# Reordering the first attention of a gated two-layer block: scores, sums, masks, and the width of a stream

### Which function is being tuned?

```python
x = x + tanh(g_xattn[0]) * L0_xattn(layernorm(x), ctx, ...)   # local attention, 8 heads of 8 channels, window 16
x = x + tanh(g_ffn[0])   * L0_ffn(layernorm(x), ...)          # x @ kernel + bias + two low-rank terms
x = x + tanh(g_xattn[1]) * L1_xattn(layernorm(x), ctx, ...)   # 32 query heads, 8 key/value heads, rotary
x = x + tanh(g_ffn[1])   * L1_ffn(layernorm(x), ...)          # top 2 of 4 low-rank experts

# L0_xattn: channels are the 64 rows of a sequence, time runs over the 512 columns
k_win, v_win = windows of 16 columns of k and v               # (B, H, hd, T, W)
dots = einsum('bhdt,bhdtw->bhtw', q, k_win) * hd ** -0.5
out  = einsum('bhtw,bhdtw->bhdt', softmax(dots), v_win)

# L0_ffn: per sequence, gate picks one of 16 adapters
A_eff = einsum('bn,nri->bri', gate, lora_A);  B_eff = einsum('bn,nor->bor', gate, lora_B)
out = x @ kernel + bias + (x @ A_eff.T) @ B_eff.T + (x @ A_shared.T) @ B_shared.T
```

### What does the change do?

Five moves in the first layer, none of which changes what is computed:

- TensorE's first scores come ahead of the value product and of the masks of the second half; the second scores come ahead of the turning of the values, and ScalarE's copies of the turned values move behind its first exponentials.
- VectorE's first three sums over layer b go ahead of the first join and between the two joins, into a buffer of the scores; the fourth goes behind the sums over layer a.
- VectorE's two operations on the mask go behind the centring of the norm that follows the feed-forward.
- One step of the second half of the feed-forward goes ahead of the turning of the sums over layer a.
- The product of attention weights and values streams 128 columns for each 32x32 tile in place of 64; the upper 64 columns are written to a part of the bank that nothing reads.

In the second attention ScalarE also keeps one group of queries in another order.

```diff
-        b_sum = PT0[:, CHUNKS - 1].rearrange("p m n -> p (m n)")
+        b_sum = S0[:, 0].rearrange("p n k -> p (n k)")
...
-            keep_values(0)
-            keep_values(1)
             exp0(0)
             exp0(1)
+            keep_values(0)
             exp0(2)
+            keep_values(1)
             keep_turned0(0)
...
             for g in range(GROUPS):
+                if g == 1:
+                    keep_q(g + 2)
                 keep_turned1(g)
-                if g + 2 < GROUPS:
+                if g == 1:
+                    keep_qT(g + 1)
+                elif g + 2 < GROUPS:
                     keep_q(g + 2)
...
-                if g + 2 < GROUPS:
+                if 0 < g and g + 2 < GROUPS:
                     keep_qT(g + 2)
...
+            dve.wait_ge(s["pt0"], 1)
+            mix(b_sum, "b_sum", ("lora_b", 0), 0)
             join0(0)
+            for c in (1, 2):
+                mix(b_sum, "b_sum", ("lora_b", 0), c)
             join0(1)
...
-            for c in range(LORA_CHUNKS):
-                mix(b_sum, "b_sum", ("lora_b", 0), c)
+            mix(b_sum, "b_sum", ("lora_b", 0), LORA_CHUNKS - 1)
...
-            dve.wait_ge(s["mask_in"], 32)
-            flat = cap[:].rearrange("p b k -> p (b k)")
-            dve.tensor_scalar(flat, flat, 0.0, -HUGE, ALU.not_equal, ALU.mult).then_inc(s["capped"], 1)
-            dve.wait_ge(s["capped"], 1)
-            dve.tensor_scalar(flat, flat, -MASKED, None, ALU.add).then_inc(s["capped"], 1)
-            dve.wait_ge(s["capped"], 2)
...
             norms[2].center(dve, xn[:], x[:])
+            dve.wait_ge(s["mask_in"], 32)
+            flat = cap[:].rearrange("p b k -> p (b k)")
+            dve.tensor_scalar(flat, flat, 0.0, -HUGE, ALU.not_equal, ALU.mult).then_inc(s["capped"], 1)
+            dve.wait_ge(s["capped"], 1)
+            dve.tensor_scalar(flat, flat, -MASKED, None, ALU.add).then_inc(s["capped"], 1)
...
             mask0(1)
-            pe.wait_ge(s["rest_in"], 16)
-            pe.matmul(v0_ps[:], w_diag[:, 2], ctx_rows[:], start=True, stop=True).then_inc(s["v0"], 1)
-            pe.wait_ge(s["q0_kept"], 1)
-            mask0(2)
...
+                            shares = PT0[taps, SEQS * half + b].rearrange("p m n -> p (m n)")
                             for strip in range(STRIPS):
                                 channels = slice(b * SEQ + strip * STRIP, b * SEQ + (strip + 1) * STRIP)
-                                last = pe.matmul(o0_ps[half][channels, j, first:first + QUAD * STRETCH],
-                                                 vT[taps, half, m, channels],
-                                                 PT0[taps, SEQS * half + b, m, strip * QUAD * STRETCH:(strip + 1) * QUAD * STRETCH],
-                                                 start=True, stop=True)
+                                from_, width = m * P + strip * QUAD * STRETCH, QUAD * STRETCH * (1 if m == TURNS - 1 and strip else 2)
+                                last = pe.matmul(o0_ps[half][channels, j, first:first + width], vT[taps, half, m, channels],
+                                                 shares[:, from_:from_ + width], start=True, stop=True)
...
             pe.wait_ge(s["k0_ev"], HALVES)
+            score0(0)
+            pe.wait_ge(s["rest_in"], 16)
+            pe.matmul(v0_ps[:], w_diag[:, 2], ctx_rows[:], start=True, stop=True).then_inc(s["v0"], 1)
+            pe.wait_ge(s["q0_kept"], 1)
+            mask0(2)
             mask0(3)
-            score0(0)
+            score0(1)
             pe.wait_ge(s["v0_ev"], 1)
             for half in range(HALVES):
                 turn_values(half)
-            score0(1)
             project_k(0, 0)
...
             feed_forward(0, 0, 1, 2, 3)
+            feed_forward(1, 0)
             pe.wait_ge(s["a_sum"], LORA_CHUNKS)
...
-            feed_forward(1, 0, 1)
+            feed_forward(1, 1)
```

More of the change, by code:

```diff
@@ L724, in negate1 @@
                 dve.wait_ge(s["score1"], g + 1)
+                if g == 0:
+                    dve.wait_ge(s["capped"], 2)
                 if g >= 2:
```

### What did one profiled run look like?

One profiled execution on the slowest core, in us unless ns is written; L12 is line 12 of the kernel. 1 busy time (PEld: TensorE's weight loads), 2 busy tenths in 40 slices (PEclk: granted clock), 3 DMA queues, 4 the chain that ended last, 5 costly groups with the idle time before them and its releaser, 6 DMA issues.

```text
span 137.3 us, 2506 instructions; the slowest of 8 cores (132.8 to 137.3 us)
## 1 busy us (share of the span) xinstructions
PE 124.4 (91%) x941; PEld 81.5 (59%) x941; DVE 89.8 (65%) x183; ACT 65.6 (48%) x162; POOL 32.5 (24%) x43
## 2 busy tenths in 40 slices
PE   4899999689859997999999989999999998999882
PEld 4869984564348553445576537566474576667840
DVE  0464889645998054057756985594655977989752
ACT  3386417300500034516849772936639459692120
POOL 5100053830792002054005210502205022000010
PEclk9999999986985699999999999999999999999997
DMA  4589998389868999999999988959800000000002
GB/s 123 139 253 284 298 281 311 100 274 191 174 258 253 234 365 270 321 329 341 324 346 327 327 317 272 246 167 286 279 14 0 0 0 5 2 2 0 0 0 76
DMA packets 6235, 26.75 MB, mean 195 GB/s; under 512 B 1520, under 2 KB 2672, under 8 KB 3280
## 3 DMA queue, kind: packets, MB, share of 16 engines
q1 hardware_dynamic: 5792, 26.10, 61.6%
q10 hardware_dynamic: 432, 0.50, 1.3%
HBM read 26.34 MB, written 0.26 MB: 194 GB/s over the span
## 4 chain that ended last, share of the span: by engine, by line
PE 65%; ACT 12%; DVE 9%; issue 7%; DMA 4%; DVEq 0%; SPq 0%; ACTq 0%
PE products L949 15%; PE products L961 9%; PE products L900 5%; PE products L1141 5%; PE products L1057 5%; ACT S L477 5%; PE products L1022 4%; DMA ctx_rows<-in_ctx 4%; PE products L1071 3%; PE products L927 2%; ACT wh L269 2%; ACT qx L463 2%; DVE wl L281 2%; DVE qx L720 2%; PE products L856 1%
## 5 line engine op out<-in xcount | busy, mean ns | idle before, releaser
L584 POOL TENSOR_TENSOR qx<-qx,tables 128x256 f32<-128x256 f32 x16 | 14.8, 945 | 46.5 <-ACT qx L463 46.5
L281 DVE TENSOR_TENSOR wl<-ring,wh 128x1024 fp32r<-128x1024 f32 x20 | 23.5, 1216 | 0.0
L269 ACT ACTIVATE wh<-ring 128x1024 fp32r<-128x1024 f32 x20 | 20.7, 1052 | 0.0
L961 PE MATMUL products<-ring,ctxT 128*128 128x512 f32 x32 | 17.2, 649 | 0.0
L1141 PE MATMUL products<-ring,vT 128*128 128x512 f32 x32 | 15.0, 605 | 0.0
L477 ACT ACTIVATE S<-S,smax 128x64 f32<-128x64 f32 x32 | 10.7, 346 | 1.1 <-DVE smax L731 1.1
L143 POOL TENSOR_TENSOR norm_rstd<-norm_moments,norm_power 128x1 f32<-128x1 f32 x4 | 2.7, 674 | 34.7 <-DVE norm_moments L135 34.7
L1141 PEld LDWEIGHTS products<-ring,vT 128*128 128x128 f32 x32 | 5.7, 189 | 6.6 <-issue 6.6
L711 DVE TENSOR_TENSOR qx<-qx,tables 128x512 f32<-128x512 f32 x8 | 7.0, 874 | 3.4 <-ACT qx L463 3.3
L727 DVE SCALAR_TENSOR_TENSOR S<-products,cap 128x256 f32<-128x256 f32 x8 | 3.4, 422 | 8.2 <-PE products L1084 8.2
L484 ACT ACTIVATE S<-products 128x256 f32<-128x256 f32 x8 | 3.0, 380 | 11.5 <-PE products L1093 11.5
(11 more groups left out here) (152 smaller groups left out, 238.3 us busy)
## 6 DMA issues: line engine op xcount, KB each, us to landing
ring<-in_weights SPq DMA_DIRECT2D x23, 1024.0 KB, 10.6
x<-in_x SPq DMA_DIRECT2D x1, 256.0 KB, 3.1
ctx_rows<-in_ctx SPq DMA_DIRECT2D x1, 256.0 KB, 5.2
ctxT<-in_ctxT SPq DMA_DIRECT2D x1, 256.0 KB, 7.0
tables<-in_tables SPq DMA_DIRECT2D x1, 256.0 KB, 10.6
PT<-in_B_shared SPq DMA_DIRECT2D x1, 256.0 KB, 8.6
small<-in_small ACTq DMA_DIRECT2D x1, 228.0 KB, 5.4
small<-in_small ACTq DMA_DIRECT2D x1, 136.0 KB, 3.3
```

The source lines that it names most:

```text
L269: act.activation(parts(use)[0][:, steps], piece(*use)[:, steps], ACT.Copy).then_inc(s["w_hi"], 1)
L281: eng.tensor_tensor(low[:, steps], piece(*use)[:, steps], high[:, steps].bitcast(F32), ALU.subtract)\
L584: pool.tensor_tensor(qsin[:, g % 2, :, here], qraw[:, g % 2, :, there], half_table(sinq, half), ALU.mult)\
L961: last = pe.matmul(bank[:], ctxT[:, k], w[:, k], start=(k == 0), stop=(k == KT - 1))
```

### How fast was the old version?

| what | value |
|---|---|
| time, median of 3 runs (lowest to highest) | 140.37 us (139.35 to 142.04) |
| the profiled execution: its time | 139.63 us |
| its span on core 6, the slowest | 137.3 us, granted clock 0.956 |
| its span on core 5 | 132.8 us, granted clock 0.998 |
| spans of the others (cores 0, 1, 2, 3, 4, 7) | 134.7, 133.0, 137.1, 137.1, 135.6, 136.9 us |
| clock of cores 0, 1, 2, 3, 4, 7 | 0.982, 0.999, 0.968, 0.970, 0.986, 0.988 |
| busy on core 6: TensorE, VectorE, ScalarE, GpSimd | 91%, 65%, 48%, 24% of the span |
| first scores begin on core 5 | 10.97 us |
| centring of the second norm ends, core 5 / core 6 | 47.97 / 52.52 us |

### What was expected?

Cores whose clock fell were taken to set the time; delays summed on undisturbed core 5 (132.8 us) up to the second norm gave -0.6 us. With shorter falls kept on some cores, it forecast 138.6 us, range 135.0 to 141.6.

### What happened to the run time?

Change in run time: +2.8%.

The change made the kernel slower: 143.67 us, the median of 6 runs (142.61 to 145.49), against 140.03 us before. The ratio is 1.028, with a 95% interval of 1.015 to 1.042. Ratios and their intervals compare only runs in the faster of the chip's two states, so they can differ from quotients of the medians. The profiled execution took 144.58 us, with a span of 142.4 us on its slowest core.

The account below looks back on a forecast made before the run.

Parts of the forecast that it names:

- counter-case: Idle 1.2 us ahead of the first scores, or longer streams, drops every core's clock: near 143.5 us; slower, chance 0.14.
- the front order: TensorE's first scores: they gain some 0.5 us, but everything behind the second scores comes about 1.3 us later.
- the wait as a mere delay: TensorE ahead of the first scores: new 1.2 us idle, slowing the kernel only if every core's clock falls.
- The sum up to the second norm: Delays on core 5 between the first scores and the second norm, summed: -0.6 us.
- the second join: VectorE: two sums of near 1.2 us each lie in a 1.58 us gap, so it starts another 0.7 us late.
- the wait for the sums over layer b: The 1.44 us wait for these sums goes.
- the gap filled by a feed-forward step: The feed-forward step put ahead fills 0.24 us.
- the additions that no longer stand behind the mask: Additions no longer held by the mask follow the feed-forward products by 0.9 us sooner.
- the 128-wide stream: Taken as free, since 128 matmul records in 1.77 us overlap already; doubled in time they would add about 3 us.
- The shorter falls: Wider streams leave TensorE less thin, but issue waits stay, so some cores keep a clock fall, a shorter one.

### Why was the prediction wrong?

It forecast 138.6 us with a range up to 141.6 us; 143.67 us was measured. Its counter-case named the cause, with the smallest chance, 0.14. That its 143.5 us came so near is in part luck, as it supposed a fall on every core, and five of eight fell.

**The main cause** is the wait that the new order gives TensorE. With the first scores ahead of the value product and two masks, TensorE stands idle for 1.1 us until the keys are there, and on five of eight cores of the profiled execution the granted clock then fell to about half, near 1.2 GHz. In that execution the three cores that kept the clock behind this wait ended at 134.1 to 136.7 us, no later than the slowest core before (137.3 us), and the five that fell at 137.6 to 142.4 us. Filling only that wait with products that nobody reads kept the clock on all cores and brought the kernel from 143.7 us to 140.4 us (by ratio to the kernel before, from 1.028 to 1.013). With TensorE's old front order, ScalarE's old order of the value copies and all other moves kept, the ratio was 1.003, so the front order is nearly the whole loss and the fall the larger part of it; how much larger isn't settled, as the intervals with and without the filler overlap (1.003 to 1.022, and 1.015 to 1.042). That order alone, in the kernel before, brought the fall on four cores and took 144.3 us (142.1 to 149.1 us in four runs) against 140.0 us.

**The step that failed: the wait as a mere delay.** The prediction saw the idle time, put it at 1.2 us (1.1 us measured), and counted it only as a part of a later start. It held a fall "on every core" for needed to make the kernel slower. But the slowest core sets the time, so that one deep fall suffices: on core 5 the way from the first scores to the first attended values took 22.33 us, against 14.25 us where the clock held.

**The sum up to the second norm** was -0.6 us. Core 1 kept its clock and shows it without the fall: from the first mask to the centring of the norm it took 38.64 us (8.70 to 47.34 us), against 39.40 us on core 5 before (8.57 to 47.97 us), so -0.76 us. That the sum came this near is luck in part, as its terms missed in both directions:

- the front order, forecast to bring everything behind the second scores 1.3 us later: +0.86 us at the first attended values. From the first scores to these it takes 1.33 us more (14.25 us, 12.92 us before), but the first scores begin 0.47 us sooner behind the first mask (1.93 us, 2.40 us before). The forecast named this gain, as some 0.5 us, but its 1.3 us is the size without it;
- the second join, forecast +0.7 us, because two sums don't fit into its gap: it began 0.47 us behind the end of its products, 0.04 us before, so +0.43 us;
- the wait for the sums over layer b, -1.44 us, and the gap filled by a feed-forward step, -0.24 us: both gone. From the centring of the first norm to the product of these sums it is 1.93 us less, where 1.68 us was forecast;
- the additions that no longer stand behind the mask, forecast -0.9 us: they begin 0.83 us behind the start of their products, 1.48 us before, so -0.65 us. The mask's operations lie behind the norm now, off the path;
- the 128-wide stream, taken as free: 1.88 us against 1.48 us in the first half and 1.89 against 1.77 us in the second, so +0.5 us. This term was put at nothing and was not; the prediction had rightly refused the full doubling of some 3 us.

**The second step that failed: the sum up to the norm taken for the sum up to the end.** In the whole change with only TensorE's front order taken back, six cores kept full clock up to 50 us, and four of them (0, 1, 3, 6) had centred the norm by 47.0 us, a microsecond ahead of the best core before (47.97 us); from the first mask to there core 1 took 37.95 us, 1.45 us less than core 5 before. Yet the kernel took 140.1 us, as before. ScalarE's next operation was a split of a weight that had not landed, for which it stood up to 5.5 us. What followed the norm took up to 90.1 us. With that split put behind the keeping of the first queries and values, the same kernel took 137.6 us, 1.7% under the kernel before, and 85.4 to 85.7 us followed the norm on every core. So a gain up to the norm was there, and was lost at a load. The kernel before was not run with the later split, but its trace leaves little to win by it: ScalarE waited at most 1.3 us there, and on seven of eight cores 84.7 to 84.9 us followed the norm whether it waited or not. In the whole change the loads came later still, since the fifth weight waits for the first attended values: on core 5 ScalarE waited 2.90 us for the weight, until 60.09 us, and 87.0 us followed the norm, against 84.8 us on the slowest core before.

**Left out of the sum:** ScalarE's other order of one group of queries. It costs some 0.5 us per core; with it taken back TensorE's third and fourth turnings of queries are 6.14 us apart, as against 6.67 us with it.

**The shorter falls.** The prediction expected that TensorE would still wait for nothing but issue here and there, and that some cores would keep a fall of the clock, a shorter one, thanks to the wider streams. In the whole change the new fall hides this. With the old front order and the other moves kept it came out: between 22 and 50 us such waits came on four cores, of 0.37 to 1.09 us, and two cores fell (0.83 from 30 to 40 us). Before it was seven cores, with waits of 0.67 to 3.00 us, and six fell. Over all runs of that kernel 52 of 80 readings of a core's mean clock are 0.99 or more, against 31 of 104 before. That the wide stream did it is not shown, as no run changed the stream alone. It is no sure guard: with the filled wait and the wide streams kept, such waits came on all eight cores, 0.33 to 3.25 us long, and three fell.

### What carries over to other kernels?

When an order is changed on the engine that is always busy, look first at whether its next operation is ready. A short wait may cost its clock: here 1.13 us of waiting cost 3.2 or 8.1 us. Work that is ready belongs there; filler saved the clock, but didn't make this kernel faster than it had been. A sum of gains up to a point is worth only what the next operations can use: ask what each engine waits for next, and if it is a load that doesn't come earlier, put another ready operation ahead of it. An operation that waits for a load and isn't needed yet should not stand first in a queue that works in order.

### What did the runs show of the hardware?

- A wait of TensorE of 1.1 us was followed by a fall of the clock on 12 of 22 cores (five of 7 with the whole change, four of 7 with only its front order, three of 8 with ScalarE's order taken back). Of the 34 cores that didn't have that wait (two of these kernels' cores, whose first products took 0.95 to 1.19 us each, so that at most 0.38 us of waiting was left, and those of the kernels before, with the filled wait, with the front order back, and with the later split) none was below 1.00 between 10 and 20 us.
- Which cores fell does not look like mere chance. On all 12, TensorE's first two groups of products had taken 0.67 us and 0.59 to 0.60 us; on each of the ten that had the wait and kept the clock, at least one of the two had taken longer (0.62 to 1.19 us). With the wait filled, four cores began with 0.67 us and 0.59 to 0.61 us, and none fell. Why the start should matter is not shown.
- What such a fall costs took two sizes: about 3.2 us on nine of the 12 cores and 8.1 us on three, between the first scores and the first attended values, each time behind a wait of 1.13 us.
- GpSimd and VectorE slowed each other where their operations met: 3.40 us against 1.89 us, and 2.88 us against 2.35 us. The Trainium skill (SBUF — State Buffer, SBUF: two separate sides) says that the two share a pair of ports to the memory, which goes to one instruction at a time where VectorE's has two inputs there and GpSimd's reads there too; the trace agrees in that both were longer. It shows no strict turns: both pairs began within 0.07 us of each other and were over after 3.47 us, where their times alone add up to 4.24 us. No run here shows the ports themselves.
